# Heads of width 16: preparation of the next batch and the end of the finished one in other steps of the loop

## The chip, the cores and the metric

One core of a Trainium2 chip (trn2). The metric is the device time of one execution, in microseconds. The kernel before has a median of 1935.96 us over three runs (1929.82 to 1938.39).

## What is computed

A decoder of two layers on x of shape (4, 512, 256): a spectral mixer, a gated cross attention and a mixture of 8 experts, then self attention with rotary features, cross attention with 16 heads of width 64, and a routed layer of 32 experts; after each a layer norm of the sum with its input. The change lies in the self attention of the second layer alone:

```python
x1 = rope(x)                                   # over all 256 features, before the projections
q, k, v = x1 @ Wq.T + bq, x1 @ Wk.T + bk, x1 @ Wv.T + bv      # 16 heads of width 16
p = softmax(q @ k.T / 4)                       # per batch and head, 512 x 512
x = layernorm(x + (p @ v) @ Wo.T + bo)
```

## The kernel before

Each of six stages is a function, and each engine has its own program within it, written out as a loop over steps; semaphores tie the engines together. `self_heads` (from L1369) does this stage. Its arrays are in fp32; operands of most products are split into a high and a low part (`srcp`, `qkp`, `STp`, `Vone`) and three products of parts make one.

**The steps.** There are 4 batches of 16 heads with 4 tiles of 128 rows: `STEPS` = 64 steps a batch, `END` = 256 steps in all. In step s TensorE does the scores of one tile for the row maxima (L1567, into one of two `MAX_BANKS`), the transposed scores of the tile 23 steps before (`ST_LAG`, L1578, into one of two `ST_BANKS`) and the values of the tile 27 steps before (`OUT_LAG`, L1594 and L1595, or L1591 for each fourth tile, into `OUT_BANKS`). VectorE takes the maximum (L1778), ScalarE the exponentials (L1649 and L1652, or L1644), GpSimd the low part `STp_lo` one step behind (L1891). The maxima of 16 tiles are transposed onto `ROW_BANK` (bank 6, L1603), copied by ScalarE (L1670) and stored by SP as one more row of `rows_q` (L1962). Every 8 steps a group of two heads is finished: ScalarE copies it (L1663), TensorE turns it onto `SPARE` (bank 7, `over_sums`, L1538), and VectorE divides by the sums in four operations (L1847 to L1852).

**The work between.** Every engine's loop body ends with what belongs to other batches, at fixed steps: `of_next(s, r)` names batch b + 1 in step r of batch b, `of_finished(s, r)` the batch that ended `OUT_LAG` + r steps after its 64 steps. Each engine executes its program in order, so all that stands in a step after a waiting instruction waits too.

- For the next batch, all on `SPARE`: `turn` (L1508) transposes x in steps 18 and 19 (ScalarE copies, L1677); VectorE (L1785) and GpSimd (L1896) make the products for the rotation in 21 and 22; in 24 and 25 VectorE combines them (L1791), ScalarE rounds (`srcp_hi`, L1684) and VectorE subtracts (`srcp_lo`, L1793). `to_stack` (L1516, products at L1505) makes half of q or k in steps 28, 31, 34 and 37; ScalarE takes the high part (L1693) and VectorE the low one (L1802), in the same step. SP stores the halves to HBM (`hop`, L1743) for q in step 30 and k in 36 and loads them as stacked rows (`stack_rows`, L1754) from step 43 on, in quarters, the fourth in step 24 of the batch itself. `v_in` (L1526) makes V in steps 40 to 46, VectorE adds the bias (L1820) and places it (L1832, L1834).
- For the finished batch, on `SPARE` too: `att_turn` (L1541) in steps 31 and 32 of the batch after it (ScalarE copies, L1707), `outs` (L1548, products at L1552) in 34 and 35; VectorE adds (`summed`, L1859) one step later each, takes the statistics (L1864, L1869), and normalizes (L1874) in steps 44 to 47. GpSimd makes `summed` from x and the bias (L1918) before.

Batch 0 has all of this ahead of step 0, on other banks; it keeps its steps. These are the step functions and the table of the halves, (step, which for batch 0, which for the others):

```python
def of_next(s, r):
    b, x = divmod(s - r, STEPS)
    return b + 1 if x == 0 and 0 <= b + 1 < B else None
STACK = ((28, (0, 0), (0, 0)), (31, (1, 0), (0, 1)), (34, (0, 1), (1, 0)), (37, (1, 1), (1, 1)))
```

Of the kernel before, what the change touches and what calls it, by code (L numbers as in the profile page):

```python
# [11 lines left out]
P = 128  # L12
# [1356 lines left out]
def self_heads(kit):  # L1369
# [23 lines left out]
    with ExitStack() as ph:  # L1393
# [104 lines left out]
        STACK = ((28, (0, 0), (0, 0)), (31, (1, 0), (0, 1)), (34, (0, 1), (1, 0)), (37, (1, 1), (1, 1)))  # L1498
        FIRST, LAST = -STEPS + 16, END + OUT_LAG + 30

        def pe():
# [6 lines left out]
            def turn(b, c):  # L1508
                if c == 0:
                    PE.wait_ge(normed.sem, normed[b])  # L1510
                PE.wait_ge(SPARE.free, SPARE.use(("x1", b, c)))
                for t in range(TB):
                    m = PE.transpose(SPARE.ap[:, t * P:(t + 1) * P], X[:, b * TB + t, c * P:(c + 1) * P], ident)
                m.then_inc(SPARE.full, 1)
# [40 lines left out]
            for s in range(FIRST, LAST):  # L1555
# [48 lines left out]
                for c in range(DC):  # L1604
                    b = of_next(s, 18 + c)
                    if b is not None:
                        turn(b, c)
                for r, *which in STACK:
                    b = of_next(s, r)
                    if b is not None:  # L1610
                        to_stack(b, *which[b > 0])
                for t in range(TB):
                    b = of_next(s, 40 + 2 * t)
# [6 lines left out]
                for c in range(DC):  # L1620
                    b = of_finished(s, 4 + c)
                    if b is not None:
                        att_turn(b, c)
                for z in range(2):
                    b = of_finished(s, 7 + z)
# [3 lines left out]
        def act():  # L1629
# [6 lines left out]
            for s in range(FIRST, LAST):  # L1636
# [34 lines left out]
                for c in range(DC):  # L1671
                    b = of_next(s, 18 + c)
                    if b is not None:
                        A.wait_ge(SPARE.full, SPARE.full_at["x1", b, c])
                        if b:
                            A.wait_ge(roped.sem, roped[b - 1, DC - 1])
                        A.activation(xT[:, c, :], SPARE.ap, ACT.Copy).then_inc(SPARE.free, 1)  # L1677
                for c in range(DC):
                    b = of_next(s, 24 + c)
# [5 lines left out]
                for r, *which in STACK:  # L1685
                    b = of_next(s, r)
# [15 lines left out]
                for c in range(DC):  # L1702
                    b = of_finished(s, 4 + c)
# [52 lines left out]
        def dve():  # L1756
# [13 lines left out]
            for s in range(FIRST, LAST):  # L1770
# [8 lines left out]
                for c in range(DC):  # L1779
                    b = of_next(s, 21 + c)  # L1780
                    if b is not None:
                        V.wait_ge(SPARE.free, SPARE.free_at["x1", b, DC - 1])
# [3 lines left out]
                for c in range(DC):  # L1786
                    b = of_next(s, 24 + c)
# [8 lines left out]
                for r, *which in STACK:  # L1796
                    b = of_next(s, r)
# [1229 lines left out]
```

## Time and profile before

| | |
|---|---|
| median of three runs | 1935.96 us (1929.82 to 1938.39) |
| the profiled execution | span 1940.6 us, 23744 instructions; no other time of it is given |
| busy in the span | PE 1664.0 us (86%), VectorE (DVE) 1144.8 (59%), ScalarE (ACT) 1013.7 (52%), GpSimd (POOL) 985.8 (51%) |
| matmuls | 7455; granted clock of TensorE 0.94 of full speed in the mean |
| DMA | 146.41 MB in 96929 packets, 75 GB/s in the mean |
| steps of this stage | from 613.4 us (first maxima) to 1003.8 us (last scores) |

PE is TensorE's matmuls, PEld its weight loads, which run beside them. Matmuls overlap in the records: one of 512 columns has 0.40 us and the next can start 0.23 us later, so PE's busy time is that of their union. Idle time of an engine counts only where another, or the end, waited for it.

### The profile page before, as it was taken

The page shows a single profiled execution, that of the slowest core. Times are in us where ns is not written, and L with a number is a line of the kernel's source. Part 1 is how long each engine was busy: PE and PEld are TensorE (multiplying, and loading weights), DVE is VectorE, ACT ScalarE, POOL GpSimd, SP SyncE. Part 2 cuts the span into 40 slices and gives each one's busy share as a digit, 9 for nine tenths or more (in the row PEclk, how much of TensorE's full clock was granted, in tenths as well). Part 3 has the DMA queues.
Part 4 walks back from the last instruction along what each step waited for, and adds up shares of the span by engine and source line. Part 5 has one row for each costly group of instructions (what it writes and reads, how often), then busy time and mean ns, then how long its engine had stood idle before and what let it go on. Part 6 is the DMA issues. An engine that isn't in the chain of part 4 may idle for free. (4 is left out here: it accounts for less than half of the span.)

```text
span 1940.6 us, 23744 instructions
## 1 busy us (share of the span) xinstructions
PE 1664.0 (86%) x7455; PEld 1211.9 (62%) x7455; DVE 1144.8 (59%) x2243; ACT 1013.7 (52%) x1942; POOL 985.8 (51%) x832
## 2 busy tenths in 40 slices
PE   5999985999955898979978989999999998589882
PEld 2677773877843665656656656666666666466651
DVE  5766664666656685868736655665575574632223
ACT  2254433455420685857784766676676675232222
POOL 3100002344233585757773765675575585068885
PEclk9999996999986899999998999999999999689996
DMA  6001004444335223132120110120121121258777
GB/s 216 1 12 33 4 19 160 122 108 119 75 95 141 77 60 83 45 81 62 23 101 14 33 38 23 34 65 25 24 65 29 28 56 29 65 124 198 181 177 174
DMA packets 96929, 146.41 MB, mean 75 GB/s; under 512 B 22727, under 2 KB 61836, under 8 KB 93974
## 3 DMA queue, kind: packets, MB, share of 16 engines
q1 hardware_dynamic: 68176, 106.75, 19.0%
q0 software_dynamic: 18432, 26.36, 7.5%
q10 hardware_dynamic: 10198, 11.80, 2.0%
q8 instruction: 61, 1.00, 0.2%
q14 instruction: 62, 0.51, 0.1%
HBM read 102.09 MB, written 36.41 MB: 71 GB/s over the span
## 5 line engine op out<-in xcount | busy, mean ns | idle before, releaser
L2485 POOL TENSOR_TENSOR STp_lo_use<-ST_use,STp_hi_use 128x512 fp32r<-128x512 f32 x256 | 337.6, 1328 | 200.0 <-ACT ST_use L2298 198.4
L1891 POOL TENSOR_TENSOR STp_lo<-ST,STp_hi 128x512 fp32r<-128x512 f32 x192 | 248.3, 1314 | 106.2 <-ACT ST L1652 104.9
L2376 DVE TENSOR_REDUCE nmax_use<-bank 128x1 f32<-128x512 f32 x256 | 173.5, 679 | 111.2 <-PE bank L2200 106.8
L2294 ACT ACTIVATE STp_hi_use<-bank 128x512 fp32r<-128x512 f32 x256 | 152.9, 597 | 161.9 <-PE bank L2226 157.9
L1778 DVE TENSOR_REDUCE nmax<-bank 128x1 f32<-128x512 f32 x256 | 171.1, 684 | 54.1 <-PE bank L1567 53.4
L1567 PE MATMUL bank<-rows_k,rows_q 65*128 65x512 f32 x256 | 135.7, 539 | 38.7 <-DVE nmax L1778 20.6
L2298 ACT ACTIVATE ST_use<-bank 128x512 f32<-128x512 f32 x256 | 151.8, 593 | 2.1 <-POOL STp_lo_use L2485 2.1
L1649 ACT ACTIVATE STp_hi<-bank 128x512 fp32r<-128x512 f32 x192 | 116.9, 609 | 57.9 <-PE bank L1578 57.6
L2200 PE MATMUL bank<-ks,qs 128*128 128x512 f32 x256 | 111.5, 436 | 9.3 <-DMA ks<-ks 8.6
L1652 ACT ACTIVATE ST<-bank 128x512 f32<-128x512 f32 x192 | 118.3, 616 | 0.0
L2904 POOL DMA_INDIRECT acc_scratch<-res,sidx_all x64 | 102.1, 1595 | 24.6 <-issue 17.1
L2210 PE MATMUL bank<-qs,ks 128*128 128x512 f32 x256 | 103.8, 405 | 8.0 <-DMA q<-rowbuf_use 7.8
L1008 POOL TENSOR_SCALAR veps<-mv 128x4 f32<-128x4 f32 x4 | 0.9, 228 | 214.1 <-DVE mv L942 214.1
L1578 PE MATMUL bank<-rows_q,rows_k 66*128 66x512 f32 x256 | 107.0, 418 | 0.9 <-ACT ST L1652 0.8
L2224 PE MATMUL bank<-STp_hi_use,V_hi 128*65 128x512 f32 x256 | 101.4, 396 | 2.6 <-POOL STp_lo_use L2485 2.6
L2211 PE MATMUL bank<-q,k 65*128 65x512 f32 x256 | 102.3, 400 | 0.0
L1567 PEld LDWEIGHTS bank<-rows_k,rows_q 65*128 65x128 f32 x256 | 51.8, 203 | 79.6 <-DVE nmax L1778 42.8
L2226 PE MATMUL bank<-STp_lo_use,V_hi 128*65 128x512 f32 x256 | 101.4, 396 | 0.0
L2225 PE MATMUL bank<-STp_hi_use,V_lo 128*64 128x512 f32 x256 | 101.0, 394 | 0.0
L2873 DVE TENSOR_SCALAR res<-bank,rows 128x256 f32<-128x256 f32 x64 | 28.0, 479 | 119.0 <-DMA acc_scratch<-res,sidx_all 110.1
L2886 POOL DMA_INDIRECT rows<-tokens_scratch,gidx_all x64 | 66.7, 1042 | 56.2 <-DVE sidx_all L2775 37.0
L1199 ACT ACTIVATE hT_hi<-bank,b 128x512 fp32r<-128x512 f32 x64 | 44.1, 689 | 95.0 <-PE bank L1104 91.5
(463 smaller groups left out, 4631.0 us busy)
## 6 DMA issues: line engine op xcount, KB each, us to landing
stage<-in_W SPq DMA_DIRECT2D x16, 1024.0 KB, 4.9
Wgu<-in_Wgu SPq DMA_DIRECT2D x32, 384.0 KB, 3.4
rows_q<-hop_scratch SPq DMA_DIRECT2D x32, 256.0 KB, 4.2
ks<-ks SPq DMA_DIRECT2D x64, 128.0 KB, 2.3
rinv<-rinv_scratch SPq DMA_DIRECT2D x64, 128.0 KB, 2.9
rows_k<-hop_scratch SPq DMA_DIRECT2D x24, 256.0 KB, 5.3
hop_scratch<-qkp_hi SPq DMA_DIRECT2D x20, 256.0 KB
X<-acc_scratch SPq DMA_DIRECT2D x8, 512.0 KB, 5.7
```

The lines of the kernel that those rows point to most:

```text
L1567: PE.matmul(bk.ap, rows_q[0:MAX_ROW, h, j * P:(j + 1) * P], rows_k[0:MAX_ROW, h, :], start=True, stop=True).then_inc(bk.full, 1)
L1578: PE.matmul(bk.ap, rows_k[:, h, kt * P:(kt + 1) * P], rows_q[:, h, :], start=True, stop=True).then_inc(bk.full, 1)
L1649: A.activation(parts_of(u)[0], bk.ap, ACT.Exp)
L1652: A.activation(ST[u % TB], bk.ap, ACT.Exp).then_inc(bk.free, 1)
L1778: V.tensor_reduce(nmax[:, i % 2, h % HS * TB + j:h % HS * TB + j + 1], bk.ap, AX.X, ALU.max, negate=True).then_inc(bk.free, 1)
L1891: G.tensor_tensor(parts_of(u)[1], ST[u % TB], plain(parts_of(u)[0]), ALU.subtract).then_inc(low.sem, low.inc(u))
L2200: PE.matmul(bk.ap, qs[z][:, j * P:(j + 1) * P], ks[z], start=True, stop=True).then_inc(bk.full, 1)
L2210: PE.matmul(bk.ap, ks[z][:, kt * P:(kt + 1) * P], qs[z], start=True, stop=False)
L2294: A.activation(STp[u % NHI][0], bk.ap, ACT.Exp)
L2298: A.activation(ST[u % NFULL], bk.ap, ACT.Exp).then_inc(bk.free, 1)
L2376: V.tensor_reduce(nmax[:, (h % 2) * TB + j:(h % 2) * TB + j + 1], bk.ap, AX.X, ALU.max, negate=True).then_inc(bk.free, 1)
L2485: G.tensor_tensor(STp[u % NHI][1], ST[u % NFULL], plain(STp[u % NHI][0]), ALU.subtract).then_inc(low["pool"].sem, low["pool"].inc(u))
```

## The change

For batches 1 to 3 the work between the steps gets other steps; batch 0 keeps those that it had. `ahead(s, first, later)` gives batch 0 at `first` and the others at `later`. On TensorE: `turn` in 2 and 5, halves in 18, 23, 26 and 30, V in 35, 38, 41 and 43; for the finished batch `att_turn` in 31 and 33, `outs` in 47 and 55. ScalarE reads a turned tile or a half one step after TensorE; VectorE reads V one step after TensorE, a half two steps after, `outs` two steps after; its part of `over_sums` moves from the step of TensorE's to the one after. VectorE's and GpSimd's products of the rotation are in 6 and 8, and in 7 and 10, the combination in 10 and 13, ScalarE's high part in 11 and 14, VectorE's low part in 13 and 16. The banks are `ROW_BANK` (with the row maxima) and `SPARE` by turns. SP stores each half in a step of its own: 21, 26, 29 and 33. Statistics go to steps 50 to 59, GpSimd's `summed` to 36, 39, 42 and 45, the root to 62, the normalization to steps 1 to 4 of the batch after.

The diff, without places where only `of_next` became `ahead` in the same manner:

```diff
+        def ahead(s, first, later):
+
+            return 0 if of_next(s, first) == 0 else of_next(s, later) or None
+
+        def x_bank(b):
+            return SPARE if b == 0 else ROW_BANK
...
-            return (SPARE, ROW_BANK, *OUT_BANKS)[2 * n + g] if b == 0 else SPARE
+            return (SPARE, ROW_BANK, *OUT_BANKS)[2 * n + g] if b == 0 else (ROW_BANK, SPARE, ROW_BANK, ROW_BANK)[2 * n + g]
...
-            return (*ST_BANKS, *MAX_BANKS)[t] if b == 0 else SPARE
+            return (*ST_BANKS, *MAX_BANKS)[t] if b == 0 else (ROW_BANK, ROW_BANK, SPARE, ROW_BANK)[t]
...
-        STACK = ((28, (0, 0), (0, 0)), (31, (1, 0), (0, 1)), (34, (0, 1), (1, 0)), (37, (1, 1), (1, 1)))
+        STACK = tuple(((28, 31, 34, 37)[k], (18, 23, 26, 30)[k], ((0, 0), (1, 0), (0, 1), (1, 1))[k], ((0, 0), (0, 1), (1, 0), (1, 1))[k]) for k in range(4))
+        TURN, ROPE, PART, COMBINE, ROPED_LOW = ((18, 2), (19, 5)), ((21, 6), (22, 8)), ((21, 7), (22, 10)), ((24, 10), (25, 13)), ((24, 13), (25, 16))
+        HOP = (21, 26, 29, 33)
+        V_IN = ((40, 35), (42, 38), (44, 41), (46, 43))
+        ATT_TURN, OUTS_AT = (4, 6), (20, 28)
+        STATS, ROOT, NORM = (23, 24, 31, 32), 35, (38, 39, 40, 41)
+
+        def with_lag(first, later, lag):
+            return first, later + lag
+
+        def place_values(g):
+            return max(48 + g, (g + 1) * HG * TB + OUT_LAG), max(46 + 2 * g, (g + 1) * HG * TB + OUT_LAG + 1)
...
                 for c in range(DC):
-                    b = of_next(s, 24 + c)
+                    b = ahead(s, *COMBINE[c])
                     if b is not None:
                         V.wait_ge(rope_part.sem, rope_part[b, c])
                         V.wait_ge(own.sem, own["rope", b, c])
                         V.tensor_tensor(turned[:, c, :], turned[:, c, :], part[:, c, :], ALU.add if c else ALU.subtract).then_inc(roped.sem, roped.inc((b, c)))
+                for c in range(DC):
+                    b = ahead(s, *ROPED_LOW[c])
+                    if b is not None:
                         V.wait_ge(src_high.sem, src_high[b, c])
                         V.tensor_tensor(srcp[1][:, c, :], turned[:, c, :], plain(srcp[0][:, c, :]), ALU.subtract).then_inc(src_low.sem, src_low.inc((b, c)))
...
-                for r, *which in STACK:
-                    b = of_next(s, r)
+                for first, later, *which in STACK:
+                    b = ahead(s, first, later + 2)
...
                 for g in range(GROUPS):
-                    b = of_batch(s, (g + 1) * HG * TB + OUT_LAG + 2)
+                    b = of_batch(s, (g + 1) * HG * TB + OUT_LAG + 3)
...
                 for z in range(2):
-                    b = of_finished(s, 8 + z)
+                    b = of_finished(s, OUTS_AT[z] + 2)
...
-                    b = of_batch(s, STEPS + OUT_LAG + 3 + t)
+                    b = of_finished(s, 9 + 3 * t)
+                    if s == END + OUT_LAG + 3 + t:
+                        b = B - 1
...
-                for n in range(2):
-                    b = of_next(s, (30, 36)[n])
+                for k, r in enumerate(HOP):
+                    n, g = divmod(k, DC)
+                    b = of_next(s, r)
                     if b:
-                        if b > 1 and n == 0:
+                        if b > 1 and k == 0:
                             for i in range(QUARTERS):
                                 SP.wait_ge(stacked[i].sem, stacked[i][b - 2, 3])
-                        for g in range(DC):
-                            SP.wait_ge(stack_bank(b, n, g).free, stack_bank(b, n, g).free_at["stack", b, n, g])
-                            hop(SP, b, n, g)
+                        SP.wait_ge(stack_bank(b, n, g).free, stack_bank(b, n, g).free_at["stack", b, n, g])
+                        hop(SP, b, n, g)
```

## Rows read from the trace of the kernel before

**Rows 1.** Stretches of the maxima (L1778): start:end, length, VectorE busy (count), clock, DMA.

```profile
613.50:634.00 20.50, 14.94 (x23) 0.50 0.38 75
613.50:698.50 85.00, 42.32 (x65) 0.79 0.31 75
```

**Rows 2.** Stretches, all engines: start:end, length, busy (count) by engine, clock, DMA, GB/s.

```profile
613.50:646.50 33.00, 27.21 (x54) 14.23 (x53) 26.24 (x43) 9.69 (x17) 9.60 (x7) 0.50 0.24 47
646.50:698.50 52.00, 48.87 (x204) 35.65 (x204) 36.90 (x68) 36.70 (x71) 31.72 (x25) 0.97 0.36 92
698.50:799.80 101.30, 89.75 (x374) 63.83 (x373) 73.08 (x141) 68.56 (x135) 69.72 (x56) 0.97 0.28 68
799.80:901.40 101.60, 89.44 (x373) 63.82 (x372) 72.98 (x141) 68.49 (x135) 69.70 (x56) 0.97 0.28 68
901.40:938.10 36.70, 36.70 (x158) 27.06 (x157) 28.06 (x57) 32.34 (x66) 32.20 (x27) 1.00 0.26 58
938.10:982.00 43.90, 40.81 (x162) 28.68 (x160) 31.28 (x61) 31.07 (x62) 32.46 (x28) 0.96 0.01 1
```

**Rows 3.** Waits, 698.5 to 901.4: who, for whom, us, times, longest.

```profile
PE bank L1567 <- DVE nmax L1778: 11.1, 12, 2.2
...
PE bank L1538 <- DVE qkp_lo L1802: 4.3, 4, 1.6
...
PE bank L1545 <- DVE qkp_lo L1802: 3.1, 2, 1.6
PE bank L1552 <- DVE qkp_lo L1802: 3.1, 2, 1.6
...
PE bank L1552 <- DVE summed L1859: 1.4, 2, 0.7
```

**Rows 4.** Timeline, 853.7 to 858: start, length, engine, instruction [idle before, releaser].

```profile
853.79 0.40 PE L1505 MATMUL bank<-srcp_hi,Wk_lo 128*128 128x512 f32 x1
854.23 0.69 ACT L1693 ACTIVATE qkp_hi<-bank,bqkv 128x512 fp32r<-128x512 f32 x1 [0.80 <-PE bank L1505]
854.95 0.75 DVE L1802 SCALAR_TENSOR_TENSOR qkp_lo<-bank,bqkv,qkp_hi 128x512 fp32r<-128x512 f32 x1 [2.52 <-ACT qkp_hi L1693]
855.72 0.57 SPq L1743 DMA_DIRECT2D hop_scratch<-qkp_hi  x1
...
855.75 1.99 PE L1552 MATMUL bank<-Wo,turned 128*128 128x256 f32 x8 [1.56 <-DVE qkp_lo L1802]
```

**Rows 5.** Timeline, 828.7 to 833, same columns.

```profile
828.76 1.28 POOL L1896 TENSOR_TENSOR part<-xT,cs 128x512 f32<-128x512 f32 x1
828.79 1.80 DVE L1791 TENSOR_TENSOR turned<-turned,part 128x512 f32<-128x512 f32 x1
...
830.63 0.63 ACT L1684 ACTIVATE srcp_hi<-turned 128x512 fp32r<-128x512 f32 x1 [2.15 <-DVE turned L1791]
...
831.29 0.98 DVE L1793 TENSOR_TENSOR srcp_lo<-turned,srcp_hi 128x512 fp32r<-128x512 f32 x1 [0.70 <-ACT srcp_hi L1684]
...
832.93 0.50 PE L1567 MATMUL bank<-rows_k,rows_q 65*128 65x512 f32 x1 [2.02 <-DVE nmax L1778]
```

**Rows 6.** Stretch with the lower clock in batch 2, all engines.

```profile
834.20:841.00 6.80, 4.72 (x11) 3.75 (x12) 4.24 (x6) 3.49 (x8) 3.42 (x3) 0.50 0.00 0
```

**Rows 7.** Groups of VectorE, 698.5 to 901.4: count, busy us, mean ns, idle before.

```profile
L1778 DVE TENSOR_REDUCE nmax<-bank 128x1 f32<-128x512 f32 x129 | 86.6, 684 | 26.9 <-PE bank L1567 26.4
...
L1791 DVE TENSOR_TENSOR turned<-turned,part 128x512 f32<-128x512 f32 x4 | 5.9, 1476 | 0.0
...
L1793 DVE TENSOR_TENSOR srcp_lo<-turned,srcp_hi 128x512 fp32r<-128x512 f32 x4 | 3.9, 984 | 2.8 <-ACT srcp_hi L1684 2.8
...
L1785 DVE TENSOR_TENSOR turned<-xT,cs 128x512 f32<-128x512 f32 x4 | 3.7, 930 | 0.0
```

**Rows 8.** First of L1754 (stack loads), then of L1962 (row loads).

```profile
DMA to landing us min/median/max: 3.0/5.2/13.3
...
DMA to landing us min/median/max: 1.8/1.8/4.3
```

More of the change, by code:

```diff
@@ L1510, in turn @@
                     PE.wait_ge(normed.sem, normed[b])
-                PE.wait_ge(SPARE.free, SPARE.use(("x1", b, c)))
+                bk = x_bank(b)
+                PE.wait_ge(bk.free, bk.use(("x1", b, c)))
                 for t in range(TB):
-                    m = PE.transpose(SPARE.ap[:, t * P:(t + 1) * P], X[:, b * TB + t, c * P:(c + 1) * P], ident)
-                m.then_inc(SPARE.full, 1)
+                    m = PE.transpose(bk.ap[:, t * P:(t + 1) * P], X[:, b * TB + t, c * P:(c + 1) * P], ident)
+                m.then_inc(bk.full, 1)
             def to_stack(b, n, g):
@@ L1604, in pe @@
                 for c in range(DC):
-                    b = of_next(s, 18 + c)
+                    b = ahead(s, *TURN[c])
                     if b is not None:
                         turn(b, c)
-                for r, *which in STACK:
-                    b = of_next(s, r)
+                for first, later, *which in STACK:
+                    b = ahead(s, first, later)
                     if b is not None:
@@ L1612, in pe @@
                 for t in range(TB):
-                    b = of_next(s, 40 + 2 * t)
+                    b = ahead(s, *V_IN[t])
                     if b is not None:
@@ L1684, in act @@
                         A.activation(srcp[0][:, c, :], turned[:, c, :], ACT.Copy).then_inc(src_high.sem, src_high.inc((b, c)))
-                for r, *which in STACK:
-                    b = of_next(s, r)
+                for first, later, *which in STACK:
+                    b = ahead(s, first, later + 1)
                     if b is not None:
@@ L1779, in dve @@
                 for c in range(DC):
-                    b = of_next(s, 21 + c)
+                    b = ahead(s, *ROPE[c])
                     if b is not None:
-                        V.wait_ge(SPARE.free, SPARE.free_at["x1", b, DC - 1])
+                        V.wait_ge(x_bank(b).free, x_bank(b).free_at["x1", b, 0])
                         if b > 2:
@@ L1795, in dve @@
                     V.memset(plain(Vone[:, TB // 2:TB]), 0.0).then_inc(own.sem, own.inc("s4 V"))
-                for r, *which in STACK:
-                    b = of_next(s, r)
+                for first, later, *which in STACK:
+                    b = ahead(s, first, later + 2)
                     if b is not None:
@@ L1810, in dve @@
                 for t in range(TB):
-                    b = of_next(s, 40 + 2 * t)
+                    b = ahead(s, *with_lag(*V_IN[t], 1))
                     if b is not None:
@@ L1892, in pool @@
                 for c in range(DC):
-                    b = of_next(s, 21 + c)
+                    b = ahead(s, *PART[c])
                     if b is not None:
-                        G.wait_ge(SPARE.free, SPARE.free_at["x1", b, DC - 1])
+                        G.wait_ge(x_bank(b).free, x_bank(b).free_at["x1", b, DC - 1])
                         G.tensor_tensor(part[:, c, :], xT[:, 1, :], cs[:, 1 - c, :], ALU.mult).then_inc(rope_part.sem, rope_part.inc((b, c)))
```

24 lines of the change are left out of this document (12 added, 12 removed).

## The prediction

> **What bounds the kernel now.** The change touches one stage, `self_heads`; its step loop, from 613.5 us on, does one score tile, one row maximum and one value tile in each of 64 steps a batch. I first cut the stage by batches, at the ends of groups of 64 row maxima. Batch 0 took 85.0 us [rows 1]. Then I read each engine in such stretches [rows 2]: batch 1 took 101.3 us, batch 2 101.6. The reader should see two things. In the first 32 steps of batch 3, where no next batch is prepared and none is finished, 36.7 us pass and TensorE is busy for all of them; VectorE has 28.06, ScalarE 32.34, GpSimd 32.20 us. So undisturbed steps cost 36.7/32 = 1.147 us each, are bound by TensorE, and the other engines have 12 to 24% to spare. In batches 1 and 2, with the same steps and the extra work between them, TensorE is busy for 89.75 and 89.44 us of 101.3 and 101.6: it idles 11.6 and 12.2 us, 23.7 together. Batch 3 after its step 32 idles 3.1 us, batch 0 after 646.5 also 3.1 us.
>
> The waits name what ends that idle time in batches 1 and 2 [rows 3]: VectorE's row maximum 11.1 us, `qkp_lo` ahead of three kinds of transposes and products 4.3 + 3.1 + 3.1, `summed` 1.4; that leaves 0.7 of the 23.7.
>
> The timeline shows how each arises. After the last of six matmuls of one q or k half (start 853.79), ScalarE takes the bank at 854.23, VectorE at 854.95, and only at 855.75 does TensorE go on, with 1.56 us idle, as the next user of the one spare bank was put in the very next steps [rows 4]. While it waited, its scores waited too: a step's users are served in program order. The other kind is the rope chain: VectorE combines (1.80 us), waits for ScalarE's `srcp_hi` at 830.63, subtracts at 831.29, all within one step of VectorE's program; the row maximum behind it comes late and TensorE has 2.02 us idle at 832.93 [rows 5]. After these gaps of batch 2 the clock was granted at the lower of its two levels (1.2 instead of 2.4 GHz) for 6.8 us; TensorE was busy for 4.72 of them [rows 6]. Batch 1 has the same mean clock, 0.97 [rows 2].
>
> **The change, for one middle batch.** Nothing is removed: all instructions and all DMAs stay, so TensorE's own work is the floor. Undisturbed steps give 64 x 1.147 = 73.4 us. TensorE was busy 89.44 us; the 4.72 us at the lower level would be about 2.4 us at the upper. The floor is 89.44 - 2.4 = 87.0 us, against 101.6: at most 14.6 us a middle batch (12.2 of idle, 2.4 of clock).
>
> (a) *Four q/k halves* go from steps 28, 31, 34, 37 to 18, 23, 26, 30, three of them on the row bank, one on the spare bank; ScalarE reads one step later, VectorE two. Two steps are 2.3 us, more than the 0.44 + 0.72 + 0.80 us from last matmul to free bank [rows 4], so 10.5/2 = 5.25 us of waits goes. (b) *Rope chain*: six VectorE instructions from steps 21 to 25 to steps 6, 8, 10, 13, 13, 16, with ScalarE a step behind each; the 11.1/2 = 5.55 us of late maxima goes, at first sight. (c) *Output products* go from steps 34 and 35 to 47 and 55 of the following batch, each taken two steps later; V products are spread, read a step later: 0.7 + 0.35 us. (d) With no such gaps the clock has no cause to fall: 2.4 us. (a) to (d) sum to 14.3 us, the floor within rounding.
>
> What comes back. (e) VectorE: the four rope and combine operations cost 930 and 1476 ns, `srcp_lo` 984 [rows 7]; a pair of each is 2 x (0.93 + 1.48 + 0.98) = 6.8 us, into 13 steps of 1.147 us in which it has 24% free, 15 x 0.24 = 3.6 us. It comes 3.2 us short. TensorE may run two maxima ahead, which covers about one; it then waits. Bounds 0.7 and 5 us (all six stretched to the 1.80 seen in [rows 5] would be 10.8 us, short by 7, less two steps of cover); I take 3, and 4 in batch 2, where four normalizations of an earlier batch also land on steps 1 to 4. (f) On the row bank the transposes at step 2 and the half at step 18 follow the row maxima by one step and wait for ScalarE's copy. No row shows it; bounds are 0 and one ScalarE step of 1.2 us each; I take 0.5 each. (g) On the spare bank there are users two steps behind `over_sums`, whose VectorE part also moves one step later: bounds 0 and 0.7 us (as `summed` now) for four of them; 1 us in all. (h) V's placement, `summed` and the statistics meet on VectorE at steps 46 to 53: 0 to 2, I take 1. Sum (e) to (h): 6 us in batch 1, 7 in batch 2. Gains 14.3 - 6 = 8.3 and 14.3 - 7 = 7.3: 15.6 us.
>
> **DMAs and queues.** The ten hop stores and sixteen stack loads for each batch stay on SP. The hops move from steps 30 and 36 to 21, 26, 29, 33. Those for q at 21 pass ahead of the four loads for the present batch at step 24, which TensorE wants only at step 48. At 33 three k hops are now ahead of the small row load that scores need at step 39, 6 x 1.147 = 6.9 us away. It lands in 1.8 us now, 4.3 at worst [rows 8]; with 3 x 0.57 us of issue (the hop in [rows 4]) ahead it fits. ScalarE's k halves now wait for q's hop landing 5 and 6 steps before; loads of this size land in 5.2 us in the median, 13.3 at worst [rows 8]. I take 0; the upper end is a rival.
>
> *Batch 3* only finishes batch 2: idle 3.1 us and a short spell of slow clock; I take 2.5 us. *Batch 0*: its first 23 steps have only row maxima, 20.5 us, VectorE busy for 14.94 [rows 1], clock at the lower level. The rope work and one q half go in there. VectorE has 5.6 us free and gets at least 4 (six operations at the maximum's 0.68; GpSimd is idle there); TensorE's order wastes part of it: cost 0 to 4, take 3. In return the later steps lose the rope stall and the four round trips, some 7 to 13 us by the middle batch, part of which was hidden since values start only at step 27: take 8. Net 5, bounds -1 and 10.
>
> Sum: 15.6 + 2.5 + 5 = 23.1 us. The profiled execution has a span of 1940.6 us, and the table gives no other time for it; the runs have a median of 1935.96, 0.24% less. I take the same gain off the median: 1935.96 - 23.1 = **1912.9 us**. With the low ends, 2 x 3 + 1 - 1 = 6 us; with the high ones, 2 x 14.6 + 3.5 + 10 = 43 us.
>
> **A rule against it.** The combine took 1476 ns in the mean, although it handles as much as the maximum, 684; it took 1.80 us where GpSimd's `part` ran from 828.76 to 830.04 [rows 5, 7]. The Trainium skill, "SBUF — State Buffer", section "Who interferes with whom", says that a VectorE instruction with two SBUF inputs and a GpSimd instruction that reads SBUF exclude each other, whichever came first going on. By that rule the trace agrees (1.80 us beside `part`), and what the sum would be by it alone is the first rival's time.
>
> **The rivals.**
> 1. *The lock decides.* The rope work moves from stalled steps, where GpSimd waited, to full ones, where it is busy for 32.20 of 36.7 us [rows 2]. Each rope operation waits for a whole GpSimd instruction and holds up the next one. VectorE then costs the 5 us end of (e), 2 us more than in the sum. GpSimd has 12% of 15 us free, 1.8 us, gets two `part` operations of 1.28 us and stands for six operations of at least 0.68: 4.8 us short, of which 4 reach the values as a late `STp_lo`. For: 1.80 us in [rows 5]. Against: values use `STp_lo` three steps later. Price: 6 us a middle batch, so 23 - 12 = 11 us of gain, **1925 us**. It decides once VectorE's rope operations average over 1.4 us.
> 2. *Everything goes.* New waits fall into slack: 2 x 14 + 3.5 + 7 = 38.5 us, **1897 us**. Against it: VectorE's 3.2 us shortage in (e).
> 3. *Slower: landings behind a fuller queue.* Step 24's four loads are in the DMA rings when q's second hop is issued at 26; ScalarE stands at k's half until it has landed, and scores behind it. In three batches there are nine such deadlines (k halves, row load), on average (6.9 + 5.7 + 6.9)/3 = 6.5 us away. If landings take the 13.3 us of the worst row, that is 9 x 6.8 = 61 us: **1974 us**. It turns the sign when they average above 6.5 + 23/9 = 9.1 us; the median 5.2 speaks against.
> 4. *It does nothing*: steps are only an order, and if the row maxima were late for another cause, the idle time stays, **1936 us**. The chain in [rows 5] speaks against.
>
> **How the numbers follow.** Forecast 0.55, lock 0.20, everything goes 0.18, landings 0.05, nothing 0.02. A measurement tells about 0.5% (9.7 us, 1926.3) from no change. Half of the lock's case is within it, 0.02 of the forecast's and all of the last: same 0.10 + 0.02 + 0.02 = 0.14; slower 0.05; faster 0.81. The range goes from below the second rival to past the first: 1893 to 1929.
>
> **What would show it.** In batches 1 and 2 of the changed kernel: no wait of TensorE for `qkp_lo`; VectorE's wait for `qkp_hi` under 0.3 us; no lower clock after step 29 of batch 0; batches of 92 to 95 us with TensorE idle under 7 us, mostly for VectorE's maximum at steps 4 to 17. Batch 0's first 23 steps should be 2 to 4 us longer. It would be wrong if batches took over 98 us; if ScalarE showed waits for DMA landings, the third rival is at work; if GpSimd's busy time rose by several us and TensorE waited for `STp_lo`, the first.

## The result and the profile after

The changed kernel took 1925.75 us (median of 13 runs, 1921.43 to 1932.31) against 1935.96 for the kernel before (median of 13 runs beside them, 1929.82 to 1939.22): ratio 0.995 [0.9939, 0.9961]. It is faster by about 10 us, 0.5%; 23.1 us were forecast. The number is that of the first rival, 1925; whether its mechanism is too is what the experiments are about. A second set of runs of the changed kernel gave 1926.76, ratio 0.9946 [0.9926, 0.9965], and one more run of the kernel before gave 1937.95.

The profiled execution has a span of 1920.1 us, 20.5 less than the one of before. Not all of that is the change's. The step loop, from the first row maximum to the last, went from 368.0 to 353.7 us in the first pair of profiles and from 367.5 to 355.2 in the second, so 14.3 and 12.3 us. What lies behind it varied by itself: from the last row maximum of this loop to the last one of the next attention, which the change does not touch, it took 641.1 and 636.3 us in the two profiles of the kernel before, 635.1 and 640.7 in those of the changed one.

The batches of the loop, cut at the ends of 64 row maxima each, and three of them cut further into eight groups of eight steps:

```
us          batch 0   batch 1   batch 2   batch 3
before        84.5     101.3     101.7      80.5
after         80.2      93.7      97.4      82.4
before, batch 1:  8.9   8.7  11.2  16.8  24.4  12.0  10.9   8.5
after,  batch 1: 11.3  13.1  10.6  11.9  12.1  12.3  10.8  11.5
after,  batch 2: 12.6  12.9  13.3  11.9  12.1  12.3  10.8  11.5
```

The two peaks of before, steps 24 to 31 and 32 to 39, are gone. The first sixteen steps, undisturbed before, take 24.4 and 25.5 us in place of 17.6. Batch 3, in which no next batch is prepared, is slower.

The stretches of the changed kernel, to be read as [rows 2] (start:end, length, busy time and count of PE, PEld, DVE, ACT and POOL, granted clock, DMA share, GB/s). They are batches 1 and 2, the first 16 steps of batch 1, the first 32 steps of batch 3, the rest of batch 3, and the three stretches at the lower clock:

```profile
692.70:786.30 93.60, 87.59 (x373) 63.79 (x372) 76.23 (x137) 68.14 (x135) 69.14 (x57) 0.98 0.30 74
786.30:883.70 97.40, 90.83 (x373) 65.77 (x372) 78.23 (x142) 68.56 (x135) 69.01 (x57) 0.95 0.29 71
692.70:717.10 24.40, 20.87 (x82) 14.31 (x81) 22.52 (x34) 18.23 (x37) 19.97 (x15) 0.93 0.20 43
883.70:924.20 40.50, 37.22 (x148) 24.89 (x147) 36.62 (x61) 31.23 (x62) 30.34 (x25) 1.00 0.23 53
924.20:966.10 41.90, 40.70 (x172) 29.44 (x170) 31.89 (x59) 32.46 (x65) 33.56 (x30) 1.00 0.01 2
704.70:708.10 3.40, 3.40 (x8) 1.99 (x7) 3.40 (x4) 1.68 (x3) 3.17 (x3) 0.50 0.30 57
800.30:803.70 3.40, 3.40 (x8) 1.97 (x7) 3.11 (x4) 1.99 (x5) 2.79 (x2) 0.50 0.01 2
810.50:817.40 6.90, 6.90 (x15) 4.60 (x16) 3.72 (x8) 3.53 (x7) 3.14 (x3) 0.51 0.02 4
```

TensorE idles 6.0 and 6.6 us in the middle batches, 12.6 instead of the 23.7 of [rows 2]. At the lower clock stand 13.7 us. For batch 3's first 32 steps the stretch of 36.7 us in [rows 2] is not the one to compare with: it runs to 938.1, and the 32nd maximum ends at 936.3. Those 32 steps of the kernel before are

```profile
901.10:936.30 35.20, 35.20 (x149) 25.84 (x148) 27.40 (x57) 30.84 (x63) 30.40 (x25) 1.00 0.27 61
```

so an undisturbed step takes 35.2/32 = 1.10 us. In the changed kernel the same steps take 40.5 us. TensorE idles 3.3 of them where it had idled none, and VectorE is busy for 36.62 us in place of 27.40, nearly as long as TensorE with 37.22.

The waits of batches 1 and 2, as [rows 3]:

```profile
ACT STp_hi L1668 <- PE bank L1597: 42.8, 35, 3.0
DVE nmax L1797 <- PE bank L1586: 32.9, 44, 3.3
...
PE bank L1586 <- DVE nmax L1797: 9.7, 10, 2.1
...
PE bank L1571 <- DVE att L1872: 2.2, 2, 1.1
DVE qkp_lo L1824 <- ACT qkp_hi L1712: 1.8, 6, 0.3
...
PE bank L1564 <- ACT turned L1726: 0.7, 2, 0.3
```

All 10.5 us for `qkp_lo` and the 1.4 for `summed` are gone. The row maximum still costs 9.7 us, nearly the 11.1 of before, and 2.2 us for `att`, VectorE's part of `over_sums`, are larger than the 0.7 of before. No row of ScalarE waits for a DMA.

### The profile page after: what moved, and what is told of

Its sections match the earlier page's. It is cut to its first block and busy times, and to the rows that moved or that the text cites. A ratio compares the mean times of both kernels' runs of the same rounds, so it can differ in the third digit from the quotient of the medians.

```text
span 1920.1 us, 23744 instructions
## 1 busy us (share of the span) xinstructions
PE 1656.3 (86%) x7455; PEld 1209.4 (63%) x7455; DVE 1166.8 (61%) x2243; ACT 1014.5 (53%) x1942; POOL 983.2 (51%) x832
## 5 line engine op out<-in xcount | busy, mean ns | idle before, releaser
L1586 PE MATMUL bank<-rows_k,rows_q 65*128 65x512 f32 x256 | 130.6, 516 | 38.9 <-DVE nmax L1797 21.5
L2928 POOL DMA_INDIRECT acc_scratch<-res,sidx_all x64 | 102.1, 1595 | 24.8 <-issue 16.5
L2235 PE MATMUL bank<-q,k 65*128 65x512 f32 x256 | 101.6, 397 | 0.0
```

The costliest lines, as they stand in the source:

```text
L1586: PE.matmul(bk.ap, rows_q[0:MAX_ROW, h, j * P:(j + 1) * P], rows_k[0:MAX_ROW, h, :], start=True, stop=True).then_inc(bk.full, 1)
L2928: G.indirect_dma_start(acc_d[e % 2], bass.IndirectOffsetOnAxis(ap=sidx[:, n:n + 1], axis=0), res[e % 2][:, t, :], None, compute_op=ALU.add ...
```

## A pause of GpSimd that was left

The forecast had nothing for batch 3's first 32 steps. The timeline shows what happens in them, from start, length, engine, instruction [idle before, releaser]. Of the kernel before:

```profile
922.91 0.40 DVE L1832 CAST Vone<-Vc 128x128 fp32r<-128x128 f32 x1
...
923.34 0.29 DVE L1834 TENSOR_TENSOR Vone<-Vc,Vone 128x128 fp32r<-128x128 f32 x1
...
923.55 1.31 DVE L1778 TENSOR_REDUCE nmax<-bank 128x1 f32<-128x512 f32 x2
...
923.72 3.82 POOL L1891 TENSOR_TENSOR STp_lo<-ST,STp_hi 128x512 fp32r<-128x512 f32 x3 [0.50 <-ACT ST L1652]
```

Of the changed kernel:

```profile
909.14 3.80 POOL L1913 TENSOR_TENSOR STp_lo<-ST,STp_hi 128x512 fp32r<-128x512 f32 x3 [0.73 <-ACT ST L1671]
...
909.26 1.25 DVE L1854 CAST Vone<-Vc 128x128 fp32r<-128x128 f32 x1
...
910.55 1.27 DVE L1856 TENSOR_TENSOR Vone<-Vc,Vone 128x128 fp32r<-128x128 f32 x1
...
911.74 1.28 DVE L1797 TENSOR_REDUCE nmax<-bank 128x1 f32<-128x512 f32 x2
...
912.47 0.50 PE L1586 MATMUL bank<-rows_k,rows_q 65*128 65x512 f32 x1 [0.44 <-DVE nmax L1797]
```

GpSimd makes `STp_lo` for three of every four tiles and pauses in the fourth, which is stored whole. The cast and the subtraction that place a group of V stood in that pause. `place_values` has `+ 1` in the term that decides for groups 2 to 7, so they now stand where GpSimd begins three operations in a row. The cast began 0.12 us behind GpSimd's first and ended at 910.51, just after that one can have ended (3.80/3 = 1.27 us each); the subtraction took as long as the second. Together they grew from 0.69 to 2.52 us; two maxima then came late and TensorE stood. The Trainium skill, "SBUF — State Buffer", section "Who interferes with whom", says that casts can take the ports which VectorE shares with GpSimd, and that whoever comes second waits for a whole instruction. By that rule this trace agrees, with 0.40 us against 1.25 for the same cast.

## Experiments

The changed kernel and the one before again, to see how far a profile repeats.

> The changed kernel as it is. Theory A (the profile shown of before was a slow one outside this stage): the time comes out near 1926 and the step loop of the stage at about 353.6 us from its first to its last row maximum, as in the first profile of the changed kernel, while the rest of the span is longer than there by some 4 us. Theory B (the stage itself varies from run to run): the step loop differs by more than 3 us between the two profiles.

Loop 355.2 us; batches 80.9, 94.5, 97.4, 82.3. The batches repeat to 0.8 us.

> The kernel before as it is. Theory A: the step loop takes 368.0 us again, and the span comes out near 1935, the 5 us less lying outside this stage. Theory B: the step loop itself is shorter by several us, so that the gain of 14.4 us in it was partly luck.

Loop 367.5 us; batches 84.3, 101.1, 101.6, 80.5. So both kernels repeat in this loop, and what differed lay outside it. A difference of a batch of over 1 us can be read from single profiles.

**Placement undone in the changed kernel.**

```
-            return max(48 + g, (g + 1) * HG * TB + OUT_LAG), max(46 + 2 * g, (g + 1) * HG * TB + OUT_LAG + 1)
+            return max(48 + g, (g + 1) * HG * TB + OUT_LAG), max(48 + g, (g + 1) * HG * TB + OUT_LAG)
```

> The changed kernel with one edit: V's placement in the steps of the kernel before, which for groups 3 to 7 is one step earlier. Theory L (lock): GpSimd has no STp_lo in each fourth step (steps 3 mod 4), and placement ran there before; one step later the cast and the subtraction meet GpSimd and take 1.25 and 1.27 us instead of 0.40 and 0.29. Then steps 8 to 31 of batch 3 return from 9.7 to about 8.8 us per eight, and with some five placements in each of four batches the kernel gains 8 to 16 us on the changed one: about 1914. Rival S (spare bank): the loss comes from VectorE's part of over_sums a step later; then nothing changes, 1926.

1916.44 us, ratio 0.9881 [0.9861, 0.9901]: 10.3 us less than the changed kernel on the same chip, as much again as the whole change gains, and 21.4 us less than the kernel before there, where the forecast was 23.1. Batches 81.3, 94.7, 93.3, 79.5; the eights of steps 8 to 31 of batch 3 fell from 9.7, 9.8 and 9.7 us to 8.8, 8.9 and 8.8, as expected. (The `+ 1` holds for groups 2 to 7, six in each of three batches; the expectation counted otherwise.) The loop, 348.8 us, shows 4.9 and 6.4 of the 10.3 us against the two profiles of the changed kernel; where the rest is gained was not found. Later, the converse:

**Placement one step later in the kernel before.**

```
-                    b = of_next(s, max(48 + g, (g + 1) * HG * TB + OUT_LAG))
+                    b = ahead(s, max(48 + g, (g + 1) * HG * TB + OUT_LAG), max(48 + g, (g + 1) * HG * TB + OUT_LAG) + 1)
```

> The kernel before with V's placement alone one step later, for batches 1 to 3. Theory L: the cast and subtraction go from 0.40 and 0.29 us to about 1.25 each, steps 8 to 31 of batch 3 go from 8.8 to 9.7 us per eight, and the kernel is slower than before by 6 to 12 us: 1943 to 1949. Rival: on the kernel before, which idles more, it costs under 3 us, and the 10 us of place_back came from how placement stands to the other moves.

1949.47 us, ratio 1.0051 [1.0031, 1.007], 10.0 us over the kernel before on its chip, for eight placements in each of three batches. The loop takes 378.9 us, 11 more. Batches 84.0, 105.3, 105.5, 84.0. The rival, under 3 us, is out. Its first 32 steps of batch 3, then those of the changed kernel with the placement undone:

```profile
910.30:951.20 40.90, 37.84 (x152) 25.68 (x151) 34.64 (x57) 31.69 (x63) 32.36 (x27) 1.00 0.23 52
```

```profile
881.20:918.90 37.70, 35.64 (x149) 25.34 (x148) 32.38 (x61) 30.99 (x62) 30.91 (x25) 1.00 0.27 57
```

The first is longer than the changed kernel's 40.50. The second is 2.5 us over the 35.2 of before, 2.2 of them in its first eight steps (11.1 against 8.9), where the normalizations now stand. The groups of VectorE over the whole loop (count, busy us, mean ns) tell the same. The casts of before have a mean over the 0.40 us shown above, since some of them, those in steps 27 and 48 to 51 of a batch, took 0.7 to 1.3 us there already. Before:

```profile
L1832 DVE CAST Vone<-Vc 128x128 fp32r<-128x128 f32 x28 | 17.9, 638 | 0.0
...
L1834 DVE TENSOR_TENSOR Vone<-Vc,Vone 128x128 fp32r<-128x128 f32 x28 | 11.1, 397 | 1.0
```

Before with the placement later:

```profile
L1856 DVE TENSOR_TENSOR Vone<-Vc,Vone 128x128 fp32r<-128x128 f32 x28 | 24.8, 884 | 1.0
L1854 DVE CAST Vone<-Vc 128x128 fp32r<-128x128 f32 x28 | 21.1, 752 | 0.0
```

The changed kernel (its last line is the normalizations, 681 ns in the mean before):

```profile
L1854 DVE CAST Vone<-Vc 128x128 fp32r<-128x128 f32 x28 | 21.4, 765 | 0.0
L1856 DVE TENSOR_TENSOR Vone<-Vc,Vone 128x128 fp32r<-128x128 f32 x28 | 19.9, 711 | 1.0
...
L1896 DVE TENSOR_SCALAR X<-summed,mv,rstd 128x256 f32<-128x256 f32 x12 | 13.1, 1112 | 0.6 <-POOL rstd L1948 0.6
```

The same with the placement undone:

```profile
L1854 DVE CAST Vone<-Vc 128x128 fp32r<-128x128 f32 x28 | 12.8, 458 | 0.0
L1856 DVE TENSOR_TENSOR Vone<-Vc,Vone 128x128 fp32r<-128x128 f32 x28 | 12.1, 433 | 1.0
```

So 21.4 + 19.9 - 12.8 - 12.1 = 16.4 us of VectorE's time come back, and 10.3 us of the kernel's.

**The rope chain's steps alone, on the kernel before.**

```
+        TURN, ROPE, PART, COMBINE, ROPED_LOW = ((18, 2), (19, 5)), ((21, 6), (22, 8)), ((21, 7), (22, 10)), ((24, 10), (25, 13)), ((24, 13), (25, 16))
```

> The kernel before with the rope chain alone moved (transposes in steps 2 and 5 on the row bank, products 6, 8, 7, 10, combination 10 and 13, low parts 13 and 16, each a step past its producer); all else in the steps of before. By the terms of the prediction: 5.5 us of waits and most of the clock's 2.4 us go and 3 to 4 come back in each middle batch, so some 4 us each and about 2 in batch 0: 10 us faster than before, 1926. By the lock theory at its strong end the chain costs in full steps what it gave in stalled ones: 1935.

1934.09 us, ratio 0.9972 [0.9954, 0.999]: the lock's 1935 and not the 1926 of the prediction's terms. Batches 81.6, 100.4, 102.0, 78.9. In batch 1, steps 16 to 31 fell from 28.0 to 19.6 us, but the first sixteen rose from 17.6 to 25.1: 8.4 gained, 7.5 given back. The 8.4 hold the clock's share too: the 6.8 us at the lower level that stood in those steps are gone, and this batch has a clock of 1.00 throughout. Its first 16 steps, then VectorE's and GpSimd's groups from 697 to 717 us:

```profile
694.50:719.60 25.10, 20.05 (x83) 13.50 (x82) 21.98 (x33) 18.64 (x37) 20.19 (x15) 1.00 0.20 42
```

```profile
L1804 DVE TENSOR_TENSOR turned<-xT,cs 128x512 f32<-128x512 f32 x2 | 3.0, 1478 | 0.0
L1810 DVE TENSOR_TENSOR turned<-turned,part 128x512 f32<-128x512 f32 x2 | 2.7, 1346 | 0.0
L1815 DVE TENSOR_TENSOR srcp_lo<-turned,srcp_hi 128x512 fp32r<-128x512 f32 x1 | 1.8, 1783 | 0.0
...
L1913 POOL TENSOR_TENSOR STp_lo<-ST,STp_hi 128x512 fp32r<-128x512 f32 x11 | 15.2, 1395 | 2.2 <-ACT ST L1671 2.2
```

**The lock taken out of it,** that is, the exclusion of VectorE and GpSimd of the first rival. In batches 1 to 3 the rotation is left out: each of VectorE's six operations becomes a row maximum of the same 128x512, which has one SBUF input.

```
-   V.tensor_tensor(turned[:, c, :], xT[:, 0, :], cs[:, c, :], ALU.mult)
+   (V.tensor_reduce(idle_col[:, c:c + 1], xT[:, 0, :], AX.X, ALU.max) if b else V.tensor_tensor(turned[:, c, :], xT[:, 0, :], cs[:, c, :], ALU.mult))
```

> The kernel rope_alone in which, for batches 1 to 3, VectorE's six operations of the rope chain are replaced by row maxima of the same 128x512 size with one SBUF input, in the same steps behind the same waits. The rotation of those batches is left out: their projections work on old contents. Theory L (two-input VectorE operations and GpSimd hold each other up): steps 0 to 15 of batch 1, 25.1 us in rope_alone against 17.6 before, fall to 19 to 21 us, and the kernel to about 1922. Rival D (VectorE simply has too much to do there, or the waits on the row bank cost it): they stay at 23 us or more, since each replacement takes 0.68 us of VectorE too.

1925.35 us, ratio 0.9946 [0.9929, 0.9964]. Batches 81.6, 97.0, 97.0, 80.4. Its first 16 steps of batch 1 take 21.8 us, between the 21 of theory L and the 23 of rival D. The same stretch and groups:

```profile
693.70:715.50 21.80, 19.61 (x83) 13.74 (x82) 18.67 (x33) 18.32 (x37) 18.27 (x15) 1.00 0.22 48
```

```profile
L1805 DVE TENSOR_REDUCE idle_col<-xT 128x1 f32<-128x512 f32 x2 | 1.3, 670 | 0.0
...
L1914 POOL TENSOR_TENSOR STp_lo<-ST,STp_hi 128x512 fp32r<-128x512 f32 x12 | 15.3, 1284 | 3.6 <-ACT ST L1672 3.6
```

So of the 7.5 us, 3.3 (25.1 - 21.8) hang on the second SBUF input: VectorE's operations fall from 1.35 to 1.78 us each to 0.67, GpSimd's from 1395 to 1284 ns. The other 4.2 remain with operations of 0.67 us. What is left there is the load: six VectorE operations, two `part`, two groups of transposes on the row bank. They were not split further.

**The output products and the end of the batch alone, on the kernel before.**

```
+        ATT_TURN, OUTS_AT = (4, 5), (20, 28)
+        STATS, ROOT, NORM = (23, 24, 31, 32), 35, (38, 39, 40, 41)
```

> The kernel before with the finished batch's output products alone moved to steps 47 and 55, each read two steps later, and the statistics, root and normalization after them; rope chain, halves, V and placement as before. Prediction's terms: the two waits of TensorE behind summed and the piling up with the halves in steps 32 to 39 go, 24.4 us falls to about 19, some 1 to 2 us come back in steps 47 to 63 and 1 to 3 at steps 0 to 4: about 3 us gained in each of three batches, 1928. Rival: in steps 32 to 39 the waits belong to the halves alone; 24.4 falls only by the 3.2 us of the products, which come back later: 1936.

1933.27 us, ratio 0.9983 [0.9962, 1.0004], no measurable change, between the 1928 and the 1936 expected. Batch 1 gains 3.1 us: steps 32 to 39 fell from 24.4 to 18.0, and 48 to 63 rose from 19.4 to 22.6. Batch 2 loses 1.4. The first sixteen steps of batch 2, before and in this kernel:

```profile
799.50:817.10 17.60, 17.60 (x74) 12.93 (x73) 13.69 (x28) 15.40 (x33) 15.18 (x12) 1.00 0.27 61
```

```profile
792.50:815.40 22.90, 21.03 (x75) 14.98 (x74) 17.97 (x32) 15.64 (x33) 16.45 (x14) 0.85 0.21 47
```

Four more VectorE operations (32 against 28) make 4.3 us of its time and 5.3 of the stretch, part of it at the lower clock (0.85).

**The halves' lags alone**, at their old steps, on the row bank; ScalarE a step later, VectorE two.

```
-            return (SPARE, ROW_BANK, *OUT_BANKS)[2 * n + g] if b == 0 else SPARE
+            return (SPARE, ROW_BANK, *OUT_BANKS)[2 * n + g] if b == 0 else ROW_BANK
...
-                    b = of_next(s, r)
+                    b = ahead(s, first, later + 1)
...
-                    b = of_next(s, r)
+                    b = ahead(s, first, later + 2)
```

> The kernel before in which the four halves stay in steps 28, 31, 34 and 37 but go to the row bank, read by ScalarE one step later and by VectorE two, each stored one step after that; all else as before. Prediction's term (a): the wait of TensorE for qkp_lo (5.25 us a middle batch) goes without any move of the rope chain: three batches less 5 each, about 1922. Rival: the row bank's own users, or the pile of att_turn and outs between, give it back as other waits: over 1930.

1927.12 us, ratio 0.9956 [0.9944, 0.9969]. Batches 83.4, 96.9, 97.9, 78.9: 4.4 and 3.8 us less, nearly all in steps 32 to 39 (24.4 to 19.7). With 9.1 us less than the kernel before on its chip, where 14 were expected, this one part gives nearly what the whole change gives.

**Halves and outputs together**, with the normalizations in GpSimd's pauses (`NORM` 40, 44, 48, 52).

> The kernel before with the halves read late on the row bank in their old steps (as halves_lagged) and the output products in steps 47 and 55 with normalization in steps 3, 7, 11, 15, but with the rope chain, V and placement as before. If the rope's move is worth nothing, as rope_alone says for middle batches, this comes within 3 us of place_back, 1918, by 8.5 + 3 us from the two parts alone and 2 to 4 us from normalization off the lock, although the rope chain still stalls TensorE in steps 20 to 27. If the parts need each other, it stays above 1922.

1928.76 us, ratio 0.9954 [0.9937, 0.997]. The outputs add nothing to the halves: batch 2's first sixteen steps are at 12.3 + 10.2 = 22.5 us. It stays above 1922, so the parts need each other: the next kernel, which has the steps of the rope chain, of the halves and of V and the later `over_sums` besides, is 12.1 us faster on the same chip.

**On the changed kernel with the placement undone:** the normalizations in GpSimd's pauses (`NORM` 40, 44, 48, 52), and `over_sums` read as before (`OUT_LAG + 3` back to `+ 2`).

> place_back with the four normalizations of the finished batch in steps 3, 7, 11 and 15, in which GpSimd has no STp_lo, instead of 1 to 4. Theory L: the first 16 steps of batches 2 and 3 lose up to 1.5 us each: 1914. Rival D: VectorE is full there anyway, nothing changes: 1916.

1916.63 us, ratio 0.9888 [0.9861, 0.9915]: no change, as rival D had it. Batches 79.8, 93.2, 93.9, 80.9.

> place_back with one more edit: VectorE's part of over_sums again in the step of TensorE's transposes. Theory L gives no change (1916, within 2 us), since its one operation on SBUF alone meets GpSimd in either step. Rival S: each later reading costs about 0.3 us on the spare bank, 32 times: 1906.

1921.11 us, ratio 0.9915 [0.9893, 0.9937]: 4.7 us more than with the later reading (4.5 on the same chip), and neither 1916 nor 1906. The later reading is thus a gain, where the forecast had a cost. The waits say where a part of it lies. In batches 1 and 2 of the kernel before, and of this one, VectorE stands for the transposes that TensorE makes in the same step:

```profile
DVE sums L1847 <- PE bank L1538: 4.1, 8, 0.7
```

```profile
DVE sums L1869 <- PE bank L1557: 3.3, 8, 0.9
```

With the later reading it has no such wait in either batch. That this alone makes the 4.7 us was not shown.

**Everything in pauses.** First the placement and the normalizations every fourth step, rope pairs in one pause each.

```
-        TURN, ROPE, PART, COMBINE, ROPED_LOW = ((18, 2), (19, 5)), ((21, 6), (22, 8)), ((21, 7), (22, 10)), ((24, 10), (25, 13)), ((24, 13), (25, 16))
+        TURN, ROPE, PART, COMBINE, ROPED_LOW = ((18, 2), (19, 5)), ((21, 7), (22, 7)), ((21, 8), (22, 8)), ((24, 11), (25, 11)), ((24, 15), (25, 15))
+        STATS, ROOT, NORM = (23, 24, 31, 32), 35, (40, 44, 48, 52)
+            return max(48 + g, (g + 1) * HG * TB + OUT_LAG), max(47 + 4 * g, (g + 1) * HG * TB + OUT_LAG)
```

> The changed kernel with VectorE's operations on SBUF alone put into the steps in which GpSimd has no STp_lo (3 mod 4): placement in 47, 51, 55, 59 and so on, normalization in 3, 7, 11, 15 of the batch after, rope products both in 7, combination both in 11, low parts both in 15 (GpSimd's parts in 8). Theory L: better than place_back by some 3 us a middle batch: about 1909. Rival: two operations of 0.68 us in a quiet step are longer than GpSimd's pause, so that they meet it all the same: within 2 us of place_back, 1915.

1914.65 us, ratio 0.9893 [0.9874, 0.9912]. Batches 79.6, 91.5, 92.0, 80.8. It is within 2 us of 1916.44, which is the rival's forecast; steps 8 to 15 of batch 1 take 14.7 us. Of the pairs in steps 7 and 11 there the second operation took 1.77 us, so two are indeed longer than the pause.

**One operation to a pause.** On the changed kernel: rope from the end of the batch before on, every fourth step; the placements of V too; the normalizations later, two at a step; GpSimd's base for `summed` at steps 44 to 47; the first half at step 20.

```
+        TURN, ROPE, PART, COMBINE, ROPED_LOW = ((18, -6), (19, -4)), ((21, -1), (22, 3)), ((21, 0), (22, 4)), ((24, 7), (25, 11)), ((24, 15), (25, 19))
+        STATS, ROOT, NORM = (23, 24, 31, 32), 35, (76, 76, 80, 80)
+            return max(48 + g, (g + 1) * HG * TB + OUT_LAG), (47, 51, 55, 59, 87, 91, 95, 99)[g]
```

> The changed kernel with every VectorE operation on SBUF alone, but for that of over_sums, in a step of its own among the sixteen a batch in which GpSimd has no STp_lo: placement in 47, 51, 55, 59 and 87, 91, 95, 99, rope chain in -1, 3, 7, 11, 15, 19 with the first half in step 20, normalizations in pairs in 39 and 43 of the next batch but one. Theory L: steps 0 to 15 of the middle batches fall from 23.9 us in place_back to about 20, steps 48 to 63 from 22 to 20: some 6 us in each of two batches and 2 in batch 3: 1903. Rival D: VectorE's load and not the lock sets them; within 3 us of place_back.

1906.7 us, ratio 0.9849 [0.9828, 0.987], and on another chip

> The kernel sixteen as it is, to stand on the same chip beside the next two: 1906 again, steps 0 to 15 of the middle batches at 20.1 us.

1905.7 us, 0.9821 [0.9797, 0.9846]. It beats both kernels: 19 us less than the changed one, and 10 less than with the placement undone. Batches of the first of the two 77.6, 87.9, 87.0, 82.5; the first sixteen steps of batch 1 take 20.1 us, as expected. Batches 1 and 2:

```profile
689.90:777.70 87.80, 85.98 (x373) 62.79 (x373) 69.89 (x137) 67.98 (x135) 68.40 (x56) 1.00 0.32 79
777.70:864.70 87.00, 85.45 (x368) 62.39 (x366) 71.53 (x142) 67.45 (x134) 68.79 (x57) 1.00 0.31 80
```

TensorE idles 1.8 and 1.6 us, and the clock never falls in these batches. Is it the pauses or the spreading?

**Rope one step earlier than that**, so in steps with GpSimd at work, still one at a time.

```
-        TURN, ROPE, PART, COMBINE, ROPED_LOW = ((18, -6), (19, -4)), ((21, -1), (22, 3)), ((21, 0), (22, 4)), ((24, 7), (25, 11)), ((24, 15), (25, 19))
+        TURN, ROPE, PART, COMBINE, ROPED_LOW = ((18, -6), (19, -4)), ((21, -2), (22, 2)), ((21, 0), (22, 4)), ((24, 6), (25, 10)), ((24, 14), (25, 18))
```

> sixteen with VectorE's six operations of the rope chain one step earlier each, in -2, 2, 6, 10, 14, 18, where GpSimd has a STp_lo; nothing else moves, and VectorE's load in any stretch of eight steps is the same. Theory L (what counts is whether GpSimd reads SBUF in that step): the six operations take 1.3 us and more instead of 0.7 and steps 0 to 15 of the middle batches rise from 20.1 to 22 or more, the kernel by 4 to 9 us, to 1910 to 1915. Rival D (it was the spreading alone that helped in sixteen): within 2 us of sixteen.

1907.38 us, ratio 0.9832 [0.9807, 0.9857], batches 76.8, 87.7, 85.9, 82.5: the same, as rival D had it; the first sixteen steps of batch 1 take 19.4 us where 22 or more were expected by theory L. The first rope operation in its two versions, in the pauses and off them:

```profile
L1804 DVE TENSOR_TENSOR turned<-xT,cs 128x512 f32<-128x512 f32 x2 | 1.5, 756 | 0.0
```

```profile
L1804 DVE TENSOR_TENSOR turned<-xT,cs 128x512 f32<-128x512 f32 x2 | 2.7, 1326 | 0.0
```

It takes 0.57 us longer, and the twelve rope operations of batches 1 and 2 together 15.1 us in place of 10.9, at no cost to the kernel. So for single operations spread like these GpSimd's pauses do not count. That it is the spreading which made the step from 1916 to 1906 was not tested alone: placements and normalizations moved with it. In batch 1, which has no normalizations in its first steps, it is 94.7 against 87.9 us. The cast and the subtraction of a placement are two in one step: there the pause counts, by 10 us.

## Why the prediction was in its range and missed over half of its gain

The step that failed most is (h), the placement of V on VectorE: it was priced at 1 us a middle batch and at nothing in batch 3, and cost about 10 us of the kernel. With it undone the change gains 21.4 us, near the 23.1; but that is no proof of the other terms, of which several missed in both directions.

- *What bounds*: right. TensorE's work was the floor; 87.0 us was worked out, and the best version has 87.8 in batch 1, which holds all of the work (its batch 2, at 87.0, has 368 matmuls and not 373). The 1.147 us of an undisturbed step were read from a stretch that was 1.8 us too long; they are 1.10. TensorE idles 6.0 and 6.6 us, under the 7 written down; batches of 93.6 and 97.4, not 92 to 95.
- *(a) the halves*, 5.25 us a batch: alone 4.4 and 3.8. Right in kind, about 1 us too large. In the changed kernel TensorE has no wait for `qkp_lo`, and VectorE's waits for `qkp_hi` are 0.3 us at most, as written.
- *(b) and (e) the rope*: 5.55 gone less 3 come back. Alone, and with the clock's share, the stalled steps give 8.4 and the full ones take 7.5 in batch 1: nearly nothing. This term was mis-sized. In the changed kernel TensorE still waits 9.7 us for late maxima in two batches, 4.85 each. The bounds of (e) were 0.7 and 5; it lies outside, since the load was set against VectorE's mean reserve over 15 steps, and neither the `part` operations and transposes nor GpSimd's delay had a price in it. Beside the other moves the rope's is worth more than alone: of the 12.1 us between halves with outputs and the kernel with all moves but the placement, about 4.5 are those of `over_sums`, and the other 7 to 8 belong to rope, halves' steps and V together.
- *(c) the outputs* 1.05, with 1 in batch 2 for the normalizations: alone, batch 1 gained 3.1 and batch 2 lost 1.4. By the difference of the two batches the normalizations of batch 2 cost 4.5 in that kernel, not 1. They do not cost this everywhere: with the placement undone batch 2 (93.3) is not longer than batch 1 (94.7). Batch 3 pays them too, for which nothing was taken: its first eight steps take 11.4 us in the changed kernel and 11.1 with the placement undone, against 8.9 before.
- *(d) no lower clock after step 29 of batch 0*: wrong. Batches 1 and 2 have 13.7 us of it with TensorE busy throughout (17.1 in the second profile); at the upper clock half would do. So 6.85 us are lost here, against 2 x 2.4 = 4.8 in the kernel before: a loss of 2 in place of a gain of 4.8. Gaps for late maxima stand ahead of it, which (e) forecast without asking what the clock would make of them.
- *(g) `over_sums` read later*, a cost of 1 a batch: a gain of 4.7 in all. Wrong in sign. TensorE's waits for the spare bank did come, 2.2 us in two batches; what the sum left out is that VectorE no longer stands for TensorE's transposes, 4.1 us in batches 1 and 2 before. Whether that is the whole of the gain stays open.
- *(h) V's placement*: the text looked at steps 46 to 53, where the first groups go, and passed over the `+ 1` for groups 2 to 7, one in every later eight of steps and in batch 3 too: 10.3 us of the kernel's median when it was undone, 10.0 when it was done alone. For 18 placements (three times six) that is 0.57 us each.
- *Batch 0*: 5 forecast, 4.3 measured; its first 24 steps 3.8 us longer (21.8 to 25.6), for which 3 were taken. *Batch 3*: +2.5 forecast, -1.9 measured; the part after step 32 did gain (41.9 against 45.3), the first 32 steps lost 5.3 (40.5 against 35.2), 2.8 of it undone with the placement (37.7).
- *DMAs*: cost nothing, as taken; the third rival is out.
- *The first rival* gave the right number with part of the right mechanism, so its number is in part luck. The lock is real (3.3 us a batch in the rope), and the twelve rope operations of batches 1 and 2 averaged 1.375 us (16.5 us in all), just under its own point of 1.4. That point decides nothing, though: with the placement undone the same twelve averaged 1.52 us and the kernel was 10 us faster. The lock's dearest place was the placement, which the rival did not name. Of the part of its price that a late `STp_lo` was to cost the values, no wait of TensorE shows anything, and GpSimd's busy time did not rise (69.14 and 69.01 us, 69.72 and 69.70 before).

The sum: 8.3 + 7.3 + 2.5 + 5 = 23.1 forecast for batches 1, 2, 3 and 0; 7.6 + 4.3 - 1.9 + 4.3 = 14.3 measured in the loop of the first pair, 12.3 in the second. So batch 3 misses most, 4.4 us, and then batch 2, 3.0. Between these and the 10 us of the medians 2 to 4 us stay open; single runs spread by 9 to 11 us.

## What to carry to other kernels

When work moves from stalled steps into full ones, cost it by the step, not by the engine's mean reserve: one long VectorE operation in every fourth step was free here, even beside GpSimd, and two in one step beside it cost about half a microsecond each time. Follow every lag in the diff to all the places where it holds, the undisturbed ones first, and look what the neighbouring engine does in exactly that step. A stall removed and a stall moved can look alike in a total; the time of each eight steps tells them apart. And price parts together as well as alone: the parts' gains did not add up here.

## What the runs showed of the hardware

The granted clock does not follow the idle gaps one by one. In batch 1 of the changed kernel it fell at 704.7, to the lower level of 1.2 GHz for 3.4 us, behind this gap (TensorE's timeline, columns as above):

```profile
702.29 0.39 PE L1614 MATMUL bank<-STp_lo,Vone 128*128 128x512 f32 x1
704.05 0.50 PE L1586 MATMUL bank<-rows_k,rows_q 65*128 65x512 f32 x1 [1.37 <-DVE nmax L1797]
```

The gap of 1.92 us that ended at 715.68 was followed by no fall; in the second profile of the same kernel the one in its place was 1.61 us, and the clock fell at 716.5, for 3.4 us. The rope chain alone had 5.0 us of idle time in the same steps, one gap of 2.89 us among it, at a clock of 1.00. Nor does the idle time of a batch tell. The kernel with fewest gaps (1.8 and 1.6 us a batch) had no fall in batches 1 and 2, but neither had the one without the rotation, in which TensorE idled 9.8 us in each:

```profile
693.70:790.70 97.00, 87.19 (x373) 62.59 (x372) 71.51 (x140) 68.78 (x135) 67.43 (x56) 1.00 0.29 71
```

So where the clock falls could not be told from the gaps here.

An operation beside GpSimd can cost less than its length suggests: in the last kernel the first rope operation grew from 756 to 1326 ns and the kernel's time did not move, while the casts of 128x128 that grew from 0.40 to up to 1.25 us, with a subtraction behind each, cost 10 us in all.
